# Ten halves per pass of the main loop in place of two, in a gated-delta-rule block with adaptive normalization and a mixture of experts

## The chip, the cores and the metric

The kernel runs on one core of one Trainium2 chip. The metric is the device time of one execution in microseconds, given as the median of several runs. Beside it stands one profiled execution of the kernel, whose trace has the start and duration of instructions on every engine: PE (matmul; PEld is its weight load), DVE, ACT, POOL, and SP, which here issues the transfers.

## The reference

One block of a transformer on x of shape 2 x 1024 x 256, in float32:

- A modulation from a vector c per batch (shift, scale and gate for each of two sublayers), and a layer norm with it.
- A gated delta rule with 16 query/key heads and 32 value heads of 128 channels. Projections to q, k, v, z; a causal convolution of four taps and SiLU on q, k and v; normalized q and k. In chunks along the sequence: a decay matrix from running sums of the gates, the inverse of a unit lower triangular matrix (I + M), and then a recurrence over the chunks with a 128 x 128 state for each value head. The output is normalized, multiplied by SiLU(z), and projected back to 256 channels.
- A second layer norm with modulation, and a mixture of eight experts (two chosen per token) with a shared one.

The reference's chunk is 64 tokens, the kernel's 128.

## The kernel before

The kernel has three blocks: preparation (layer norm, gates), the delta rule, and the experts. The change touches only the second.

The delta rule's work is cut into 32 halves, one for each query/key head and batch (`HALVES = HQK * BATCH`, 16 x 2). A head's weights are the same in its two halves; the batch picks the tokens. In each half the engines do two things at once, in an interleaved order that is written out by hand for every engine (`ORDER`):

- stage A of the half that comes next: projections (P, L686), convolution (conv, L1017 and L1022), transposes (R, K, V), products with k (KK), the block solve (D), and the three levels of the triangular inverse (X and M, L745 to L770, DVE's L1134 and L1144, POOL's L1261 and L1274);
- stage B of the present half: the recurrence over eight chunks (Ba, L783 and L784; Bb, L794; Bc, L803 and L805), the gate z (Z, L815), the transposes of the output (O) and its projection (Y, L832).

Tiles that pass from stage A to stage B have two copies, and a half uses them by its parity. Each engine runs its own instruction stream. All synchronization is by semaphores that only count up, so a wait compares with a number that grows from half to half. In the loop, that number is a register expression: the loop's counter r times a stride, plus a constant.

PE, DVE, ACT and POOL run through the halves in `run_halves`. A first half with stage A alone comes before the loop and two more come after it. The 30 halves between run in a loop, two to an iteration, of batch 0 and 1:

```
one(Half(0, -1, bb=False))
with eng.Fori(0, HALVES // 2 - 1) as r:
    one(Half(r, 0))
    one(Half(r, 1))
one(Half(HALVES // 2 - 1, 0))
one(Half(HALVES // 2 - 1, 1, a=False))
```

`one` issues the steps of the half in the engine's order, and then a drain of the engine that counts up `half_done`. SP has a loop of its own of the same 15 iterations. For each half it waits until all four engines have finished the half before (L640), and then issues the loads of the weights (wq, cw, col, wz, wo, L641 to L650). They are for the halves that follow. It then runs `blocks_step`: the traffic through DRAM that gathers the diagonal blocks for the solve and spreads their inverses (eight issues to Tw and eight to vT, L621), and at the end the load of the gate rows (gb, L654).

The helpers of class Half (`A`, `B`, `before`, `loads_a`, `loads_b`, `nth`) work out the count that a wait needs from r and the place b of the half in its iteration.

Of the kernel before, what the change touches and what calls it, by code (L numbers as in the profile page):

```python
# [40 lines left out]
GU = 8  # L41
NG = UNITS // GU
HALVES = HQK * BATCH
TAPS = 4
EPS_LN, EPS_RMS = 1e-5, 1e-6
C_T, C_X = 64.0, 4096.0
# [61 lines left out]
class Half:  # L108
# [14 lines left out]

    def A(self, per, k):

        return self.r * (2 * per) + ((self.b + 1) * per + k)

    def B(self, per, k):
        return self.r * (2 * per) + (self.b * per + k)

    def before(self):

        return self.r * 2 + (self.b + 1)

    def loads_a(self, per):

        return self.r * per + ((self.b + 1) // 2 + 1) * per

    def loads_b(self, per):
        return self.r * per + (self.b // 2 + 1) * per  # L140

    def bank(self, fill):
        return self.fill[fill] % 2
# [7 lines left out]
    def nth(self, fill):  # L151

        i = self.fill[fill] // 2 + 1
        if not self.later:
            return i
        return self.r * (2 * self.per_bank) + (self.bank_base + self.b * self.per_bank + i)


def blocks(t, s, g, part, odd):
# [6 lines left out]
def build(nc, d_x, d_wqkv, d_wz, d_wo, d_conv, d_wba, d_dt, d_alog, d_norm, d_c, d_wmod,  # L166
          d_gate, d_wg, d_wu, d_wd, d_cst, d_lmask, d_ipat, d_expert, d_lower, out):
    rows_dram = nc.dram_tensor("gate_rows", (HALVES, UNITS * CH), F32).ap()
    cols_dram = nc.dram_tensor("gate_columns", (HALVES, P, 2, UNITS), F32).ap()
    n_dram = nc.dram_tensor("n_rows", (UNITS, P + 1, P), F32).ap()  # L170
    t_dram = nc.dram_tensor("block_inverses", (2, 2, UNITS, NB_, BS, BS), F16).ap()
    with ExitStack() as keep:
# [104 lines left out]
        with ExitStack() as c1:  # L277
# [20 lines left out]
            rows = sb("rows", [P, 4, P], ctx=c1)  # L298
            colpack = sb("colpack", [P, 2, HALVES, UNITS], ctx=c1)
            cst1 = sb("cst1", [P, 2, P], ctx=c1)  # L300
# [142 lines left out]
        half_done = {e: sem(f"half_done_{e}") for e in ("pe", "act", "dve", "pool")}  # L443
        ld_w = [sem(f"weights_loaded{i}") for i in range(2)]
        ld_zo = [sem(f"zo_loaded{i}") for i in range(2)]
# [16 lines left out]
        s_nl = sem("n_low")  # L462
# [35 lines left out]
        with ExitStack() as c2:  # L498
# [32 lines left out]
            wq = [sb2(f"wq{i}", [P, KT, 4 * HD]) for i in range(2)]  # L531
            wz = [sb2(f"wz{i}", [P, KT, RATIO * HD]) for i in range(2)]
            wo = [sb2(f"wo{i}", [P, RATIO, DM]) for i in range(2)]
            cw = [sb2(f"cw{i}", [P, 4, TAPS]) for i in range(2)]
            col = [sb2(f"col{i}", [P, 2, UNITS]) for i in range(2)]
# [34 lines left out]
            def run_halves(eng, name, step, first=None):  # L570


                def one(h):
                    for s in h.steps(name):
                        step(h, s)
                    eng.drain().then_inc(half_done[name], 1)

                one(Half(0, -1, bb=False))
                with eng.Fori(0, HALVES // 2 - 1) as r:
                    one(Half(r, 0))  # L580
                    one(Half(r, 1))
                one(Half(HALVES // 2 - 1, 0))
                one(Half(HALVES // 2 - 1, 1, a=False))

            def constants(eng):

# [8 lines left out]
            @block.sync  # L595
            def _(sp):
                sp.dma_start(Tw[:].bitcast(mybir.dt.uint32).rearrange("p u i -> p (u i)")[:, 0:LV * 64],
                             d_lmask.rearrange("p l c -> p (l c)")).then_inc(s_mask, 16)
                sp.dma_start(Tw[:].rearrange("p u i -> p (u i)")[:, 512:512 + LV * 64],
                             d_ipat.rearrange("p l c -> p (l c)")).then_inc(s_mask, 16)  # L600
                def blocks_step(h):

                    for i in range(4):
                        sp.wait_ge(s_nscaled, h.A(4, i + 1))
                        sp.dma_start(n_dram[4 * i:4 * i + 4, 0:P, :].rearrange("u j i -> j u i"),
                                     gb[:, 4 * i:4 * i + 4, :]).then_inc(s_nst, 16)
                    sp.wait_ge(s_nst, h.A(64, 64))
                    sp.dma_start(NB[:].rearrange("p (k r) -> p k r", r=BS),
                                 bass.AP(n_dram.tensor, 0, [[BS * P + BS, UNITS * NB_], [P, BS], [1, BS]])
                                 ).then_inc(s_nblk, 16)  # L610
                    sp.wait_ge(s_wh, h.A(2, 2))
                    sp.dma_start(t_dram[0].rearrange("z u k r c -> (u k) z (r c)"), WH[:, 0].rearrange("p z r c -> p z (r c)")).then_inc(s_tst, 16)
                    sp.wait_ge(s_wt, h.A(1, 1))
                    sp.dma_start(t_dram[1].rearrange("z u k r c -> (u k) z (r c)"), WH[:, 1].rearrange("p z r c -> p z (r c)")).then_inc(s_ttst, 16)
                    for y_, (t, stored, landed) in enumerate(((T16, s_tst, s_t16), (TT16, s_ttst, s_tt16))):
                        sp.wait_ge(s_zero, h.A(2, y_ + 1))
                        waited_alone(sp)
                        sp.wait_ge(stored, h.A(16, 16))
                        for k in range(NB_):
                            at = slice(k * BS, (k + 1) * BS)  # L620
                            sp.dma_start(t[at].rearrange("r z u i -> r (z u) i")[:, :, at],  # L621
                                         t_dram[y_, :, :, k].rearrange("z u r c -> r (z u) c")).then_inc(landed, 16)

                for kh, b in ((0, 0), (0, 1)):
                    sp.dma_start(wq[b][:], d_wqkv[kh]).then_inc(ld_w[b], 16)
                    sp.dma_start(cw[b][:], d_conv[kh]).then_inc(ld_w[b], 16)
                    sp.dma_start(col[b][:], cols_dram[BATCH * kh + b]).then_inc(ld_w[b], 16)
                    if b == 0:
                        sp.dma_start(gb[:].rearrange("p u t -> p (u t)"),
                                     rows_dram[0].partition_broadcast(P)).then_inc(ld_gb, 16)  # L630
                        sp.dma_start(wz[b][:], d_wz[kh]).then_inc(ld_zo[b], 16)
                        sp.dma_start(wo[b][:], d_wo[kh]).then_inc(ld_zo[b], 16)
                blocks_step(Half(0, -1, bb=False))
                sp.wait_ge(s_nl, 4)
                sp.dma_start(gb[:].rearrange("p u t -> p (u t)"),
                             rows_dram[1].partition_broadcast(P)).then_inc(ld_gb, 16)
                with sp.Fori(0, HALVES // 2 - 1) as r:
                    for b in range(2):
                        for e in ("pe", "act", "dve", "pool"):
                            sp.wait_ge(half_done[e], r * 2 + (b + 1))  # L640
                        sp.dma_start(wq[b][:], d_wqkv[bass.ds(r + 1, 1)].rearrange("a p k n -> p (a k) n")  # L641
                                     ).then_inc(ld_w[b], 16)
                        sp.dma_start(cw[b][:], d_conv[bass.ds(r + 1, 1)].rearrange("a p i t -> p (a i) t")
                                     ).then_inc(ld_w[b], 16)
                        sp.dma_start(col[b][:], cols_dram[bass.ds(r * 2 + (b + 2), 1)].rearrange(
                            "a p z u -> p (a z) u")).then_inc(ld_w[b], 16)
                        kz = r + b
                        sp.dma_start(wz[1 - b][:], d_wz[bass.ds(kz, 1)].rearrange("a p k n -> p (a k) n")
                                     ).then_inc(ld_zo[1 - b], 16)
                        sp.dma_start(wo[1 - b][:], d_wo[bass.ds(kz, 1)].rearrange("a p k n -> p (a k) n")  # L650
                                     ).then_inc(ld_zo[1 - b], 16)
                        blocks_step(Half(r, b))
                        sp.wait_ge(s_nl, r * 8 + (b + 2) * 4)
                        sp.dma_start(gb[:].rearrange("p u t -> p (u t)"),  # L654
                                     rows_dram[bass.ds(r * 2 + (b + 2), 1)].rearrange("a n -> (a n)"
                                     ).partition_broadcast(P)).then_inc(ld_gb, 16)
                for e in ("pe", "act", "dve", "pool"):
                    sp.wait_ge(half_done[e], HALVES - 1)
                sp.dma_start(wz[1][:], d_wz[HALVES // 2 - 1]).then_inc(ld_zo[1], 16)
                sp.dma_start(wo[1][:], d_wo[HALVES // 2 - 1]).then_inc(ld_zo[1], 16)  # L660
                blocks_step(Half(HALVES // 2 - 1, 0))


            @block.tensor
# [888 lines left out]
```

## Time and profile before

| what | value |
|---|---|
| median of 3 runs | 3607.14 us (3599.48 to 3612.33) |
| profiled execution, its own time | 3609.0 us |
| span of the profiled execution, first to last instruction | 3607.4 us |
| granted PE clock, mean over the span | 0.903 of full speed |
| PE busy | 2937.7 us, 81% |
| DVE, ACT, POOL busy | 66%, 53%, 33% |
| main loop, 15 iterations of two halves | from 186.71 to 3039.69 us |

A busy share is the share of the span in which the engine worked on an instruction; waits, register work and branches count as idle. The granted clock is PE's, in parts of its full 2.4 GHz; it moves between that and 1.2 GHz.

### The profile page before, as it was taken

What the parts mean: (1) busy time and instruction counts of PE and PEld (TensorE: products, weight loads), DVE (VectorE), ACT (ScalarE), POOL (GpSimd) and SP (SyncE); (2) the same over time, 40 slices, a digit from 0 to 9 for tenths busy, and PEclk for the clock granted to TensorE, in tenths of its full rate; (3) what the DMA queues carried; (4) which work ended last, traced back from release to release, by engine and by line L of the source; (5) the groups of instructions that cost most, each with busy time, mean ns of one, the idle gap of its engine ahead of it and who ended that gap; (6) DMA issues with size and microseconds to landing.
All of it is one profiled execution on the core that took longest, in us unless ns stands there. A gap on an engine that the chain in (4) does not pass through costs nothing. (4 is left out here: it accounts for less than half of the span.)

```text
span 3607.4 us, 67592 instructions
## 1 busy us (share of the span) xinstructions
PE 2937.7 (81%) x22030; PEld 2051.7 (57%) x22030; DVE 2372.6 (66%) x5171; ACT 1900.2 (53%) x4529; POOL 1194.7 (33%) x1544
## 2 busy tenths in 40 slices
PE   5578888888887878887887878888888888768999
PEld 4356566656665656566665555665666566644343
DVE  3577777767677767676777777776767677533222
ACT  1366566656665656565665656665666566520010
POOL 0243334333333443344343334433333344300000
PEclk7699999989999999898999989998999899878999
DMA  1211111111111111111111111111111111120000
GB/s 50 66 44 44 44 42 33 43 42 44 40 41 39 44 45 44 45 44 43 33 44 44 44 44 38 36 43 42 44 40 41 39 44 38 20 88 0 6 6 12
DMA packets 461875, 142.28 MB, mean 39 GB/s; under 512 B 360089, under 2 KB 443289, under 8 KB 456628
## 3 DMA queue, kind: packets, MB, share of 16 engines
q1 hardware_dynamic: 461492, 137.43, 15.8%
q8 instruction: 209, 3.42, 0.4%
q14 instruction: 174, 1.43, 0.1%
HBM read 92.54 MB, written 44.83 MB: 38 GB/s over the span
## 5 line engine op out<-in xcount | busy, mean ns | idle before, releaser
L686 PE MATMUL pp<-hT,wq 128*128 128x512 f32 x1024 | 488.2, 616 | 22.9 <-DVE XI L1211 16.0
L1283 POOL TENSOR_SCALAR ff<-oss,rq 128x2 f32<-128x2 f32 x256 | 92.4, 361 | 881.2 <-ACT t L970 869.4
L1261 POOL TENSOR_TENSOR XI<-raw,XI 128x512 f16<-128x512 f32 x192 | 222.0, 1156 | 402.8 <-ACT XI L926 400.7
L783 PE MATMUL bk<-S,qk 128*128 128x256 f32 x512 | 190.1, 455 | 185.0 <-DVE S L1161 127.6
L686 PEld LDWEIGHTS pp<-hT,wq 128*128 128x128 f32 x1024 | 192.7, 198 | 238.0 <-issue 178.3
L1152 DVE SCALAR_TENSOR_TENSOR R<-bk,neg,vs 128x128 f32<-128x128 f32 x512 | 155.7, 346 | 258.0 <-PE bk L784 253.1
L794 PE MATMUL bk<-R,TT 128*128 128x128 f32 x1024 | 205.1, 333 | 103.9 <-ACT t L954 101.1
L815 PE MATMUL pp<-wz,hT 128*128 128x256 f32 x1024 | 273.7, 416 | 0.0
L794 PEld LDWEIGHTS bk<-R,TT 128*128 128x128 f32 x1024 | 170.8, 230 | 179.3 <-DVE R L1152 73.0
L954 ACT ACTIVATE t<-bk,eg 128x128 f32<-128x128 f32 x512 | 159.0, 361 | 214.7 <-DVE R L1152 214.7
L1181 DVE SCALAR_TENSOR_TENSOR on<-o,ff,zs 128x128 f32<-128x128 f32 x512 | 196.1, 429 | 113.1 <-POOL ff L1289 94.1
L863 ACT ACTIVATE raw<-pp 128x512 f32<-128x512 f32 x256 | 148.7, 593 | 229.5 <-PE pp L686 229.4
L717 PE MATMUL pp<-identity,vT 128*128 128x128 f32 x512 | 114.9, 385 | 178.9 <-ACT vT L868 178.9
L1022 DVE SCALAR_TENSOR_TENSOR qk<-raw,cw,qk 128x1024 f32<-128x1024 f32 x192 | 246.7, 1285 | 6.8
L1022 DVE SCALAR_TENSOR_TENSOR vT<-raw,cw,vT 128x1024 f32<-128x1024 f32 x192 | 246.7, 1285 | 6.8
L832 PE MATMUL pp<-onT,wo 128*128 128x512 f32 x512 | 249.6, 610 | 0.9 <-ACT onT L985 0.9
L783 PEld LDWEIGHTS bk<-S,qk 128*128 128x128 f32 x512 | 85.6, 204 | 259.0 <-DVE S L1161 181.2
L1134 DVE COPY_PREDICATED raw<-lmask,tx 128x512 f32<-128x512 uint8 x192 | 140.8, 733 | 127.1 <-issue 112.8
L815 PEld LDWEIGHTS pp<-wz,hT 128*128 128x128 f32 x1024 | 207.2, 213 | 28.1
L745 PEld LDWEIGHTS tx<-Tw,N 128*128 128x128 f16 x4608 | 187.9, 106 | 58.9 <-issue 48.0
L745 PE MATMUL tx<-Tw,N 128*128 128x64 f16 x4608 | 196.8, 204 | 15.5 <-DMA Tw<-block_inverses 12.2
L970 ACT ACTIVATE t<-o 128x128 f32<-128x128 f32 x512 | 152.7, 302 | 106.6 <-DVE o L1172 103.0
(214 smaller groups left out, 6935.5 us busy)
## 6 DMA issues: line engine op xcount, KB each, us to landing
gb<-gate_rows SPq DMA_DIRECT2D x32, 1024.0 KB, 6.1
n_rows<-gb SPq DMA_DIRECT2D x128, 256.0 KB, 2.3
wq<-in_wqkv SPq DMA_DIRECT2D x32, 512.0 KB, 3.2
wz<-in_wz SPq DMA_DIRECT2D x32, 256.0 KB, 3.2
wo<-in_wo SPq DMA_DIRECT2D x32, 256.0 KB, 4.0
block_inverses<-WH SPq DMA_DIRECT2D x64, 128.0 KB, 1.8
NB<-n_rows SPq DMA_DIRECT2D x32, 128.0 KB, 3.0
Tw<-block_inverses SPq DMA_DIRECT2D x256, 16.0 KB, 2.8
```

What stands on the lines that cost most here:

```text
L686: last = mm(ps[:], wq[a][:, kt, co:co + HD], hT[:, kt, at:at + BLK], start=(kt == 0), stop=(kt == KT - 1))
L745: last = mm(tx[g][:, u * 64:(u + 1) * 64], N16[:, n, g * GU + u, :], blocks(T16, size, g, t, 0)[:, u], start=(k == 0 and u == 0), stop=(k ...
L783: mm(bk[:, 0:256], qk[b][:, 1, c * CH:(c + 1) * CH], S[:], start=True, stop=True)
L794: last = mm(bk[:, r * HD:(r + 1) * HD], TT[b][:, 2 * c + r, :], R[:, r * HD:(r + 1) * HD], start=True, stop=True)
L815: last = mm(ps[:, j * 256:(j + 1) * 256], hT[:, kt, at:at + CH], wz[b][:, kt, :], start=(kt == 0), stop=(kt == KT - 1))
L832: last = mm(ps[:], wo[b][:, r, nt * P:(nt + 1) * P], onT[:, r, :], start=(r == 0), stop=(r == RATIO - 1))
L954: last = nc.scalar.activation(t1[c % 2][:, r * HD:(r + 1) * HD], bk[:, 256 + r * HD:256 + (r + 1) * HD], ACT.Copy, scale=eg[b][:, 2 * c + ...
L970: last = nc.scalar.activation(t1[c % 2][:, r * HD:(r + 1) * HD], o[c % 2][:, r * HD:(r + 1) * HD], ACT.Square, accum_out=oss[c % 2][:, r:r ...
L1022: v.scalar_tensor_tensor(t, raw[i % 2][:, k:k + SEQ], w[:, k:k + 1], t, ALU.mult, ALU.add).then_inc(s_conv, 1)
L1152: last = v.scalar_tensor_tensor(R[:, r * HD:(r + 1) * HD], bk[:, r * HD:(r + 1) * HD], neg[b][:, u:u + 1], vs[b][:, c, r, :], ALU.mult, AL ...
L1181: last = v.scalar_tensor_tensor(on[(c // 2) % 2][:, c % 2, r * HD:(r + 1) * HD], o[c % 2][:, r * HD:(r + 1) * HD], ff[c % 2][:, 2, r:r + 1 ...
L1261: g_.tensor_tensor(blocks(XI[l - 1], size, 0, 1, 0), XF[g].rearrange("p u (q e) -> p u q e", e=size), blocks(XI[l - 1], size, 0, 0, 0), AL ...
```

## The change

An iteration of the loop holds ten halves, and there are three iterations in place of 15. The 30 halves in the loop, and the ones before and after it, are the same, and so are each engine's instructions for a half and their order. Strides and constants in the counts follow: a stride is ten halves' worth of increments where it was two. SP's loop has the same ten halves; the buffer is picked by the half's parity i, and the number of the weights is worked out from r and b.

```diff
+ROUND = 10
+ROUNDS = (HALVES - 2) // ROUND
...
     def A(self, per, k):
-        return self.r * (2 * per) + ((self.b + 1) * per + k)
+        return self.r * (ROUND * per) + ((self.b + 1) * per + k)
...
     def before(self):
-        return self.r * 2 + (self.b + 1)
+        return self.r * ROUND + (self.b + 1)
...
     def loads_a(self, per):
-        return self.r * per + ((self.b + 1) // 2 + 1) * per
+        return self.r * (ROUND // 2 * per) + ((self.b + 1) // 2 + 1) * per
...
                 one(Half(0, -1, bb=False))
-                with eng.Fori(0, HALVES // 2 - 1) as r:
-                    one(Half(r, 0))
-                    one(Half(r, 1))
-                one(Half(HALVES // 2 - 1, 0))
-                one(Half(HALVES // 2 - 1, 1, a=False))
+                with eng.Fori(0, ROUNDS) as r:
+                    for b in range(ROUND):
+                        one(Half(r, b))
+                one(Half(ROUNDS, 0))
+                one(Half(ROUNDS, 1, a=False))
...
-                with sp.Fori(0, HALVES // 2 - 1) as r:
-                    for b in range(2):
+                with sp.Fori(0, ROUNDS) as r:
+                    for b in range(ROUND):
+                        i, k = b % 2, r * (ROUND // 2) + (b + 2) // 2
                         for e in ("pe", "act", "dve", "pool"):
-                            sp.wait_ge(half_done[e], r * 2 + (b + 1))
-                        sp.dma_start(wq[b][:], d_wqkv[bass.ds(r + 1, 1)].rearrange("a p k n -> p (a k) n")
-                                     ).then_inc(ld_w[b], 16)
+                            sp.wait_ge(half_done[e], r * ROUND + (b + 1))
+                        sp.dma_start(wq[i][:], d_wqkv[bass.ds(k, 1)].rearrange("a p k n -> p (a k) n")
+                                     ).then_inc(ld_w[i], 16)
...
                         blocks_step(Half(r, b))
-                        sp.wait_ge(s_nl, r * 8 + (b + 2) * 4)
+                        sp.wait_ge(s_nl, r * (4 * ROUND) + (b + 2) * 4)
...
-                blocks_step(Half(HALVES // 2 - 1, 0))
+                blocks_step(Half(ROUNDS, 0))
```

## Rows read from the trace of the kernel before

**Rows 1.** The page: span, and busy time with share and instructions of each engine.

```profile
span 3607.4 us, 67592 instructions
...
PE 2937.7 (81%) x22030; PEld 2051.7 (57%) x22030; DVE 2372.6 (66%) x5171; ACT 1900.2 (53%) x4529; POOL 1194.7 (33%) x1544
```

**Rows 2.** Stretches, 14 halves behind a taken branch: length, busy (instructions), PE clock.

```profile
372.32:469.33 97.01, 79.12 (x657) 57.77 (x655) 69.33 (x154) 57.44 (x139) 37.47 (x49) 0.91 0.18 41
...
2086.04:2184.86 98.82, 79.93 (x657) 57.91 (x656) 68.99 (x154) 57.56 (x139) 37.34 (x49) 0.90 0.18 41
...
sum 1360.54, PE 1104.39 PEld 805.88 DVE 970.25 ACT 805.27 POOL 524.22; mean PE 78.89 PEld 57.56 DVE 69.30 ACT 57.52 POOL 37.44
```

**Rows 3.** The same for the 14 halves entered without a branch.

```profile
469.33:563.55 94.22, 79.55 (x657) 59.03 (x656) 69.22 (x154) 57.61 (x139) 37.92 (x49) 0.89 0.18 42
...
2184.86:2277.15 92.29, 75.18 (x657) 55.17 (x655) 68.98 (x154) 57.44 (x139) 37.54 (x49) 0.96 0.18 43
...
2947.57:3039.69 92.12, 76.76 (x657) 56.68 (x656) 69.50 (x154) 57.72 (x139) 36.92 (x49) 0.93 0.19 43
sum 1306.83, PE 1091.61 PEld 807.99 DVE 969.09 ACT 806.57 POOL 520.49; mean PE 77.97 PEld 57.71 DVE 69.22 ACT 57.61 POOL 37.18
```

**Rows 4.** Timeline at a seam with a branch: start, duration, [idle before <- releaser].

```profile
756.06 0.37 SPq L641 DMA_DIRECT2D wq<-in_wqkv  x1
...
758.82 1.22 PE L783 MATMUL bk<-S,qk 128*128 128x256 f32 x2 [3.74 <-issue]
...
759.03 1.28 ACT L879 ACT_TABLE_LOAD   x1 [3.31 <-issue]
```

**Rows 5.** Timeline at the next seam, without a branch.

```profile
852.13 0.69 PE L783 MATMUL bk<-S,qk 128*128 128x256 f32 x2
...
852.94 1.28 ACT L879 ACT_TABLE_LOAD   x1 [0.29 <-issue]
```

**Rows 6.** Waits over the span: us in total, times, longest.

```profile
PE bk L783 <- issue: 55.8, 16, 4.2
```

**Rows 7.** DMA queues in 752 to 762 us (branch), then 849 to 859: packets, MB.

```profile
q8 instruction: 2, 0.03, 1.3%
q14 instruction: 4, 0.03, 1.2%
...
q8 instruction: 1, 0.02, 0.7%
```

**Rows 8.** PE's timeline behind a seam with a branch, then behind one without.

```profile
567.65 1.22 PE L783 MATMUL bk<-S,qk 128*128 128x256 f32 x2 [3.71 <-issue]
...
573.68 0.61 PE L794 MATMUL bk<-R,TT 128*128 128x128 f32 x4
...
661.00 0.69 PE L783 MATMUL bk<-S,qk 128*128 128x256 f32 x2
...
665.39 0.61 PE L794 MATMUL bk<-R,TT 128*128 128x128 f32 x4
```

**Rows 9.** Stretches of 11.55 us behind a seam with a branch, and without.

```profile
564.00:575.55 11.55, 7.90 (x20) 4.48 (x21) 5.56 (x19) 5.04 (x12) 0.59 (x1) 0.85 0.32 99
...
660.95:672.50 11.55, 9.31 (x30) 5.15 (x30) 9.64 (x24) 7.51 (x16) 0.58 (x1) 1.00 0.29 94
```

**Rows 10.** Stretches: the loop's first two halves, and the half behind its exit.

```profile
186.71:278.49 91.78, 75.52 (x655) 55.29 (x656) 68.93 (x153) 57.45 (x139) 36.51 (x49) 0.94 0.19 43
278.49:372.32 93.83, 78.24 (x657) 57.75 (x656) 69.03 (x154) 57.49 (x139) 36.90 (x49) 0.91 0.18 42
3039.69:3134.02 94.33, 79.03 (x657) 59.01 (x656) 69.01 (x154) 57.77 (x139) 36.82 (x49) 0.89 0.13 25
```

**Rows 11.** Timelines of SP in an early and a later half, and of POOL.

```profile
245.99 4.04 SPq L621 DMA_DIRECT2D Tw<-block_inverses  x8
...
911.05 4.05 SPq L621 DMA_DIRECT2D Tw<-block_inverses  x8
...
772.68 0.27 POOL L1283 TENSOR_SCALAR ff<-oss,rq 128x2 f32<-128x2 f32 x1 [16.96 <-ACT t L970]
```

More of the change, by code:

```diff
@@ L124, in A @@
     def A(self, per, k):
-        return self.r * (2 * per) + ((self.b + 1) * per + k)
+        return self.r * (ROUND * per) + ((self.b + 1) * per + k)
     def B(self, per, k):
-        return self.r * (2 * per) + (self.b * per + k)
+        return self.r * (ROUND * per) + (self.b * per + k)
     def before(self):
-        return self.r * 2 + (self.b + 1)
+        return self.r * ROUND + (self.b + 1)
     def loads_a(self, per):
-        return self.r * per + ((self.b + 1) // 2 + 1) * per
+        return self.r * (ROUND // 2 * per) + ((self.b + 1) // 2 + 1) * per
     def loads_b(self, per):
-        return self.r * per + (self.b // 2 + 1) * per
+        return self.r * (ROUND // 2 * per) + (self.b // 2 + 1) * per
     def bank(self, fill):
@@ L155, in nth @@
             return i
-        return self.r * (2 * self.per_bank) + (self.bank_base + self.b * self.per_bank + i)
+        return self.r * (ROUND * self.per_bank) + (self.bank_base + self.b * self.per_bank + i)
 def blocks(t, s, g, part, odd):
@@ L636, in _ @@
                              rows_dram[1].partition_broadcast(P)).then_inc(ld_gb, 16)
-                with sp.Fori(0, HALVES // 2 - 1) as r:
-                    for b in range(2):
+                with sp.Fori(0, ROUNDS) as r:
+                    for b in range(ROUND):
+                        i, k = b % 2, r * (ROUND // 2) + (b + 2) // 2
                         for e in ("pe", "act", "dve", "pool"):
-                            sp.wait_ge(half_done[e], r * 2 + (b + 1))
-                        sp.dma_start(wq[b][:], d_wqkv[bass.ds(r + 1, 1)].rearrange("a p k n -> p (a k) n")
-                                     ).then_inc(ld_w[b], 16)
[L643 to L651, printed above, removed]
@@ new lines, in _ @@
+                            sp.wait_ge(half_done[e], r * ROUND + (b + 1))
+                        sp.dma_start(wq[i][:], d_wqkv[bass.ds(k, 1)].rearrange("a p k n -> p (a k) n")
+                                     ).then_inc(ld_w[i], 16)
+                        sp.dma_start(cw[i][:], d_conv[bass.ds(k, 1)].rearrange("a p i t -> p (a i) t")
+                                     ).then_inc(ld_w[i], 16)
+                        sp.dma_start(col[i][:], cols_dram[bass.ds(r * ROUND + (b + 2), 1)].rearrange(
+                            "a p z u -> p (a z) u")).then_inc(ld_w[i], 16)
@@ L652, in _ @@
+                        kz = r * (ROUND // 2) + (b + 1) // 2
+                        sp.dma_start(wz[1 - i][:], d_wz[bass.ds(kz, 1)].rearrange("a p k n -> p (a k) n")
+                                     ).then_inc(ld_zo[1 - i], 16)
+                        sp.dma_start(wo[1 - i][:], d_wo[bass.ds(kz, 1)].rearrange("a p k n -> p (a k) n")
+                                     ).then_inc(ld_zo[1 - i], 16)
                         blocks_step(Half(r, b))
-                        sp.wait_ge(s_nl, r * 8 + (b + 2) * 4)
+                        sp.wait_ge(s_nl, r * (4 * ROUND) + (b + 2) * 4)
@@ L654, in _ @@
                         sp.dma_start(gb[:].rearrange("p u t -> p (u t)"),
-                                     rows_dram[bass.ds(r * 2 + (b + 2), 1)].rearrange("a n -> (a n)"
+                                     rows_dram[bass.ds(r * ROUND + (b + 2), 1)].rearrange("a n -> (a n)"
                                      ).partition_broadcast(P)).then_inc(ld_gb, 16)
```

## The prediction

> **What bounds the kernel now.** I read the profile from the whole to the seam. The page first: PE is busy for 2937.7 of 3607.4 us [rows 1], so nothing else is near the bound, yet PE also stands idle for almost a fifth of the span, and the question is whether any of that idle time lies where the change acts. The change acts at the ends of halves, so I then cut the main loop into halves. The cuts are at the drain that closes each half on PE. Two calls of the view by stretches give 14 halves that PE enters over the loop's taken branch and 14 that it enters in straight line from the half before (r, 0 to r, 1). Both kinds issue the same 657 matmuls with PE's own work in the same order. The branched ones take 1360.54 us together, 97.18 each, the straight ones 1306.83 us, 93.35 each [rows 2, 3]. The difference is 3.84 us a half, 53.7 us over the loop, and this is where the reader should look.
>
> What fills it is seen in the timeline at one seam of each kind. At the branch PE's first matmul of the new half (L783) comes after 3.74 us of idle time, and ACT's first instruction (L879) after 3.31 us; both are put down to "issue", that is, to nothing that the profile sees them wait for [rows 4]. At the straight seam the same matmul starts at 852.13 with no idle time, and ACT waits 0.29 us [rows 5]. The waits of the first steps are the same in the two halves, so it isn't a wait for a semaphore. SP's first load of the half goes out at 756.06, inside the gap, and so it is not the cause either: SP waits for all four compute engines to have finished the old half, and it is off and running 2.7 us before PE [rows 4]. Over the whole run PE lost 55.8 us to "issue" ahead of L783, the longest 4.2 us [rows 6]; the 14 taken branches are nearly all of it, some 3.9 us each. In these microseconds the instruction queues move two packets (q8) and four (q14); around the straight seam they move one (q8) and none [rows 7]. I read the gap as engines that fetch their code anew after jumping back.
>
> **What the change does, part by part.** *Taken branches.* Fifteen iterations take 14 branches back; three take 2. Twelve go. By the means of the two kinds of half that is 12 x 3.84 = 46 us. By the gap alone it is 12 x (3.9 - 0.1) = 46 us as well.
>
> *What comes after the gap.* The two readings agree, but that agreement is partly an accident of PE's clock, and so I do not stop there. From the first L783 to the first L794 PE takes 573.68 - 567.65 = 6.03 us in a branched half and 665.39 - 661.00 = 4.39 us in a straight one, 1.64 us more [rows 8]. The reason is the clock: over 11.55 us behind the same two seams it is granted at 0.85 with a branch and at 1.00 without, and PE is busy 7.9 and 9.3 us [rows 9]. After the gap PE runs for a while at the lower of its two levels, 1.2 GHz. So a branched half without its gap and its slow start would take 97.18 - 3.84 - 1.64 = 91.7 us if all of the slow start is on the path, and 93.3 us if none of it is. I take the middle, 92.5 us. That is also close to the short kind of straight half: these are of two kinds, 8 at about 94.2 us with a granted clock of 0.89, and 6 at 92.1 to 92.3 us at 0.93 to 0.96 [rows 3]. The 12 halves then give 12 x (97.18 - 92.5) = 56 us. The other 14 straight halves I leave at their mean.
>
> *The clock in a longer straight run* is the unknown. In the kernel before, each straight half of the loop follows a branched one, and where PE's clock falls within it is set by that. With five times as long a run the mixture can come out otherwise. Bounds from the rows: if all 26 straight halves are of the long kind, the loop's 28 halves take 26 x 94.2 + 2 x 97.2 = 2643.6 us against 1360.54 + 1306.83 = 2667.4, a gain of 24 us; if all are short at 92.2, 2591.6 us, a gain of 76 us. The trace has straight halves behind straight ones at the loop's ends: the loop's first iteration has 91.78 and then 93.83 us, and the last straight half of the loop, 92.12, is followed over the loop's exit by 94.33 [rows 3, 10]. So both kinds do occur in a row, and neither excludes the other. This is why I stay with 56 us, between the ends.
>
> *SP and POOL.* Their bodies grow fivefold as well. At a branch they pay little now: SP issues inside PE's gap, and POOL's first instruction of a half waits 16.96 us for ACT [rows 4, 11]. If they too fetch at the two remaining branches, at ACT's 3.31 us each, POOL's wait covers it, and SP's loads are for the half after; without that cover it is 2 x 3.3 = 7 us. Straight-line code that they have not run before they pass without a hitch: in SP's first pass through the body its eight issues to Tw take 4.04 us, in a later one 4.05 us [rows 11]. I put this at nothing.
>
> *Registers and addresses.* Waits still compare with a multiple of r plus a constant; only the constants differ. The trace's groups hold no row for this arithmetic. Its bound from below is nothing; from above, if each of the 26 straight seams came to cost as much as ACT's 0.29 us of issue [rows 5], 8 us. I take nothing, as the straight seam on PE has no idle time in front of it. The half itself, its transfers and the code outside the loop stay as they are.
>
> **Sum.** The profiled execution takes 3609.0 us for its span of 3607.4; it lies 1.9 us above the median of the runs, 3607.1. The span's 3607.4 less 56, with 1.6 around it, makes 3553 us, and the median of the runs by the same step 3551. I forecast 3552 us, 1.5% faster.
>
> **Rivals.** *The clock takes half of it back.* Long straight halves throughout, or a few worse: the worst branched half, 98.82 us, is 95 us without its gap [rows 2], and 26 of these with two branched halves would be 26 x 95.0 + 194.4 = 2664 us, no gain at all. For it: short halves were followed by long ones in both pairs above. Against it: 6 of 14 straight halves are short, and the branched ones without their gap look nearer to short. It gives 3575 to 3596 us, about the all-long bound of 3607 - 24 = 3583.
>
> *The branch itself is cheap, and nothing moves.* If the 3.7 us were due to something that every second half has anyway, the gap would stay where it is, and only the branch instruction would be saved. The seam's own rows speak against it: PE's and ACT's first steps are the same in both kinds of half, with the same waits, and the loop's exit, a seam of the same half (r, 1) with no branch taken, leads into a half of 94.33 us and not 97 [rows 10]. The time would be 3606.
>
> The Trainium skill, Advanced Engine Details and Errata, section Control Flow Timing, prices a compare-and-branch at about 108 ns. By that price alone 12 branches would be worth an estimated 1.3 us, and the time would be 3606 us. This trace disagrees: the seam with the branch has 3.74 us of idle PE where the other has none.
>
> *Slower: straight-line fetching that stalls.* SP's and POOL's bodies are short enough now to go round without a fetch that shows; at ten halves they stream all the time. If POOL lost ACT's 3.31 us once a half at a place on the path (its ff steps, for which DVE waits), 30 halves would lose 99 us against 56 won: 3650 us. It decides from 56 / 30 = 1.9 us a half. Against it stand SP's even issue times in its first pass, and the first iteration, new code for every engine, whose halves of 91.78 and 93.83 us are no longer than later ones [rows 10, 11].
>
> The Trainium skill, Runtime: NRT & Kernel Launch, section Instruction fetch mechanics, says that fetching in sequence is mostly hidden, while a taken branch out of the small window of loaded code stalls. By that rule the third rival gives no loss in sequence; the trace agrees at PE's straight seams, and for SP and POOL beyond the first pass no run here shows it yet.
>
> **How the numbers follow.** Forecast (a mixture of both kinds of straight half, 3530 to 3574): 0.70. More of the short kind than that, below 3530: 0.06. The clock takes half back, 3575 to 3596: 0.16. Little or nothing moves, by the worst halves or the cheap branch: 0.05. Slower: 0.03. A measurement here can tell about 0.3%, or 11 us, from no change. Faster is 0.70 + 0.06 + 0.16 = 0.92, same 0.05, slower 0.03. The range reaches down to the all-short bound, 3607 - 76 = 3531, and a little below, 3528, and up to the all-long bound of 3583.
>
> **What would show it.** PE's issue time ahead of L783 should fall from 55.8 us to some 8 to 10, with two gaps of 3.7 to 4.2 us, at the ends of the 10th and 20th half of the loop. Halves between should last 92 to 94.4 us with a granted clock of 0.89 to 0.96; if many last 95 or more at full issue, the clock has taken the gain. q8 should move a dozen or more packets fewer. ACT's wait by "issue" at L879 should fall along with PE's. The forecast is wrong if gaps of some microseconds appear on POOL or SP in mid-half with DVE waiting behind them, or if PE keeps a gap at the seams inside the long body.

## The result, and the profile after

| | before | after |
|---|---|---|
| median | 3606.9 us, 4 runs (3599.5 to 3612.3) | 3566.6 us, 4 runs (3560.2 to 3570.5) |
| ratio after / before | | 0.9884, 95% interval 0.9863 to 0.9904 |
| span of the profiled execution | 3607.4 us | 3565.8 us |
| 28 halves, the loop's third to its last | 2667.4 us | 2622.8 us |

The kernel became 1.2% faster; the forecast was 1.5% (3552 us), with a range that holds the measured time. The loop gave 44.6 us in the profiled executions and the rest of the program took 3.0 us more.

The page of the kernel after, for [rows 1], and its instruction queues (packets, MB, share of the DMA):

```profile
span 3565.8 us, 67256 instructions
...
PE 2901.8 (81%) x22030; PEld 2025.0 (57%) x22030; DVE 2377.3 (67%) x5171; ACT 1897.5 (53%) x4529; POOL 1191.6 (33%) x1544
...
q8 instruction: 183, 3.00, 0.4%
q14 instruction: 172, 1.41, 0.1%
```

The two waits that show the branch are PE's at the seam (L786, which was L783; for [rows 6]) and ACT's (L882, which was L879):

```profile
PE bk L786 <- issue: 8.5, 4, 4.0
```

```profile
  issue: 15.3, 31
```

In the kernel before, ACT's wait (total, times, longest) and the queue q8 read:

```profile
ACT L879 <- issue: 51.8, 31, 3.8
...
q8 instruction: 209, 3.42, 0.4%
```

PE's went from 55.8 to 8.5 us, and two gaps are left, of 3.96 and 3.77 us. So the branch did what the prediction said. But the loop is not the row of 92 to 94 us halves that was hoped for. Below are the stretches of five neighbouring halves, the 7th to the 11th of the loop (length, busy time of PE, PEld, DVE, ACT and POOL, granted clock, and the DMA's share and GB/s); the last is behind a taken branch. Then come three sums: the 20 straight halves that show nothing unusual, the six that do, and all 28.

```profile
741.38:833.58 92.20, 75.25 (x657) 55.24 (x656) 69.01 (x154) 57.43 (x139) 37.56 (x49) 0.96 0.19 43
833.58:929.97 96.39, 78.06 (x657) 56.98 (x656) 70.67 (x154) 57.44 (x139) 37.32 (x49) 0.93 0.18 41
929.97:1026.22 96.25, 79.97 (x657) 58.90 (x656) 71.09 (x154) 57.52 (x139) 36.09 (x49) 0.89 0.18 41
1026.22:1120.38 94.16, 79.35 (x657) 59.11 (x656) 69.24 (x154) 57.71 (x139) 36.74 (x49) 0.89 0.18 42
1120.38:1217.38 97.00, 78.90 (x657) 57.74 (x656) 69.44 (x154) 57.55 (x139) 37.46 (x49) 0.91 0.18 42
...
sum 1851.15, PE 1527.32 PEld 1124.76 DVE 1380.13 ACT 1149.43 POOL 745.11; mean PE 76.37 PEld 56.24 DVE 69.01 ACT 57.47 POOL 37.26
...
sum 577.73, PE 473.74 PEld 347.41 DVE 425.19 ACT 344.90 POOL 220.15; mean PE 78.96 PEld 57.90 DVE 70.87 ACT 57.48 POOL 36.69
...
sum 2622.78, PE 2158.98 PEld 1587.66 DVE 1944.16 ACT 1609.38 POOL 1040.21; mean PE 77.11 PEld 56.70 DVE 69.43 ACT 57.48 POOL 37.15
```

The 20 last 1851.15 / 20 = 92.56 us each. The six last 577.73 / 6 = 96.29 us, as long as a half behind a branch, and there is no gap at their seams. They are the 8th and 9th half of the iteration in all three iterations, to within 0.2 us the same each time. Their DVE is busy 70.9 us where the others' is busy 69.0. That is the clue: a thing that returns with the place in the code, and it shows on DVE.

DVE's timeline through the block solve (NB to WH) in the 7th half, then in the 8th, and one line of the 9th:

```profile
789.44 0.49 DVE L1078 TENSOR_SCALAR NB<-NB 128x256 f32<-128x256 f32 x1
...
790.05 0.17 DVE L1084 COPY W<-NB 128x8 f32<-128x8 f32 x1
790.26 0.17 DVE L1088 TENSOR_TENSOR PR<-NB,W 128x8 f32<-128x8 f32 x1
...
791.88 0.46 DVE L1115 TENSOR_TENSOR PR<-W,XR 128x64 f32<-128x64 f32 x2
...
796.96 0.29 DVE L1126 TENSOR_SCALAR WH<-W 128x256 f16<-128x256 f32 x1
797.29 0.43 DVE L1128 SCALAR_TENSOR_TENSOR WH<-W,WH 128x256 f16<-128x256 f32 x1
...
881.71 0.49 DVE L1078 TENSOR_SCALAR NB<-NB 128x256 f32<-128x256 f32 x1
...
882.32 0.17 DVE L1084 COPY W<-NB 128x8 f32<-128x8 f32 x1
882.69 0.17 DVE L1088 TENSOR_TENSOR PR<-NB,W 128x8 f32<-128x8 f32 x1 [0.20 <-DVE W L1084]
...
884.31 1.42 DVE L1115 TENSOR_TENSOR PR<-W,XR 128x64 f32<-128x64 f32 x2
...
890.25 1.63 DVE L1126 TENSOR_SCALAR WH<-W 128x256 f16<-128x256 f32 x1
891.92 0.42 DVE L1128 SCALAR_TENSOR_TENSOR WH<-W,WH 128x256 f16<-128x256 f32 x1
...
980.81 0.17 DVE L1098 TENSOR_TENSOR W<-W,PR 128x8 f32<-128x8 f32 x1 [0.28 <-DVE PR L1094]
```

POOL's timeline at the same places:

```profile
792.17 3.09 POOL L1240 TENSOR_TENSOR N<-gb,N 128x512 f16<-128x512 f32 x2
...
797.90 1.80 POOL L1253 MEMSET vT<- 128x2048 f32 x1
...
884.39 2.36 POOL L1240 TENSOR_TENSOR N<-gb,N 128x512 f16<-128x512 f32 x2
...
889.93 1.80 POOL L1253 MEMSET vT<- 128x2048 f32 x1 [0.29 <-PE pp L720]
```

Read the two side by side. From the first to the last instruction the solve takes 797.72 - 789.44 = 8.28 us in the 7th half and 892.34 - 881.71 = 10.63 us in the 8th. Near its start DVE stands idle for 0.20 us between L1084 and L1088, which it does not in the 7th half. With DVE that little later, the second of its two small products L1115 starts at 884.49, behind POOL's L1240 at 884.39, where in the 7th half it starts at 792.06, ahead of 792.17; and the pair takes 1.42 us, not 0.46. After that the two engines pass each other differently, and L1126 starts 0.32 us behind POOL's memset and takes 1.63 us, not 0.29: it ends at 891.88, just behind the memset's end at 891.73. In the 9th half the same happens with an idle 0.28 us a few instructions further on: the pair L1115 takes 2.43 us there, and L1126 1.23.

What becomes of 2.4 us on DVE, in PE's timeline and clock (7th half, then 8th):

```profile
798.28 0.70 PE L786 MATMUL bk<-S,qk 128*128 128x256 f32 x2 [0.77 <-DVE S L1164]
...
892.91 1.22 PE L786 MATMUL bk<-S,qk 128*128 128x256 f32 x2 [3.14 <-DVE S L1164]
```

```profile
796.00:815.00 19.00, 14.21 (x128) 11.89 (x127) 9.10 (x24) 10.50 (x32) 9.54 (x15) 0.91 0.44 84
...
889.00:908.00 19.00, 13.02 (x69) 10.17 (x68) 8.33 (x19) 8.11 (x25) 5.61 (x7) 0.73 0.43 83
```

PE waits 3.14 us for the state S, which DVE makes behind the solve, and runs part of the time behind it at the lower clock: over these 19 us the granted clock is 0.73 of full, and 0.91 in the half before. So 0.2 us at one place becomes 2.4 us on DVE and 4.2 us of the half.

**Theories.** A: a boundary between two blocks of DVE's code costs DVE 0.2 to 0.28 us wherever it falls. A half of DVE's code is a little under two blocks of 128 instructions: the trace has 250 or 251 in a half, register work and waits included, and the two late places lie 256 apart. So the boundary moves through the half by a few instructions from half to half. In the 8th and 9th it stands in the solve. B: POOL or SP, which now stream their code, are late. C: PE's clock alone makes these halves long.

### The profile page after: what moved, and what is told of

It reads as the page before. It is cut to its first block and busy times, and to the rows that moved or that the text cites. A ratio compares the mean times of both kernels' runs of the same rounds, so it can differ in the third digit from the quotient of the medians.

```text
span 3565.8 us, 67256 instructions
## 1 busy us (share of the span) xinstructions
PE 2901.8 (81%) x22030; PEld 2025.0 (57%) x22030; DVE 2377.3 (67%) x5171; ACT 1897.5 (53%) x4529; POOL 1191.6 (33%) x1544
## 3 DMA queue, kind: packets, MB, share of 16 engines
q14 instruction: 172, 1.41, 0.1%
## 5 line engine op out<-in xcount | busy, mean ns | idle before, releaser
L689 PE MATMUL pp<-hT,wq 128*128 128x512 f32 x1024 | 480.9, 608 | 21.3 <-DVE XI L1214 16.0
L786 PE MATMUL bk<-S,qk 128*128 128x256 f32 x512 | 184.2, 442 | 164.2 <-DVE S L1164 152.8
L797 PE MATMUL bk<-R,TT 128*128 128x128 f32 x1024 | 196.4, 322 | 108.8 <-ACT t L957 106.9
L1184 DVE SCALAR_TENSOR_TENSOR on<-o,ff,zs 128x128 f32<-128x128 f32 x512 | 187.8, 413 | 113.8 <-POOL ff L1292 93.0
L786 PEld LDWEIGHTS bk<-S,qk 128*128 128x128 f32 x512 | 84.0, 200 | 239.6 <-DVE S L1164 208.1
L966 ACT ACTIVATE yl<-bk,slc 128x128 f32<-128x128 f32 x512 | 159.2, 362 | 91.2 <-PE bk L797 91.0
```

Source lines behind the costliest of these rows:

```text
L689: last = mm(ps[:], wq[a][:, kt, co:co + HD], hT[:, kt, at:at + BLK], start=(kt == 0), stop=(kt == KT - 1))
L786: mm(bk[:, 0:256], qk[b][:, 1, c * CH:(c + 1) * CH], S[:], start=True, stop=True)
L797: last = mm(bk[:, r * HD:(r + 1) * HD], TT[b][:, 2 * c + r, :], R[:, r * HD:(r + 1) * HD], start=True, stop=True)
L966: last = nc.scalar.activation(t[:, r * HD:(r + 1) * HD], bk[:, r * HD:(r + 1) * HD], ACT.Copy, scale=k[:, 2 * c + r:2 * c + r + 1])
L1184: last = v.scalar_tensor_tensor(on[(c // 2) % 2][:, c % 2, r * HD:(r + 1) * HD], o[c % 2][:, r * HD:(r + 1) * HD], ff[c % 2][:, 2, r:r + 1 ...
```

## The experiments

All ten kernels compute the whole reference; where one adds work, it is named. Ratios are to the kernel before, run beside them on the same chip.

| run | what | median, us | ratio (95%) |
|---|---|---|---|
| e1_dve24 | ten halves, 24 memsets on DVE ahead | 3537.5 | 0.9783 (0.9767 to 0.9800) |
| e2_dve128 | ten halves, 128 memsets on DVE ahead | 3570.4 | 0.9872 (0.9856 to 0.9889) |
| e3_before_dve90 | two halves, 90 memsets on DVE ahead | 3719.3 | 1.0285 (1.0267 to 1.0302) |
| e4_pool24 | ten halves, 24 memsets on POOL ahead | 3569.2 | 0.9870 (0.9854 to 0.9887) |
| e5_six | six halves per iteration | 3548.2 | 0.9817 (0.9783 to 0.9850) |
| e6_three10 | ten on PE, ACT, DVE only | 3565.3 | 0.9868 (0.9837 to 0.9899) |
| e7_two10 | ten on SP, POOL only | 3598.7 | 0.9950 (0.9936 to 0.9964) |
| e8_pe10 | ten on PE only | 3581.6 | 0.9919 (0.9895 to 0.9943) |
| e10_thirty256 | thirty halves, DVE's code held at 256 | 3520.7 | 0.9740 (0.9709 to 0.9770) |
| e11_pool10 | ten on POOL only | 3599.4 | 0.9969 (0.9957 to 0.9981) |

**Where the code stands.** Four kernels move code by adding instructions ahead of the halves and do nothing else; a line number is then one or more higher than in the kernel they start from.

```diff
+                for j in range(24):
+                    last = v.memset(pad[:, j:j + 1], 0.0)
+                last.then_inc(s_init, 1)
                 dve.wait_ge(s_mask, 32)
```

> The changed kernel with 24 one-column memsets added on DVE ahead of its wait for the masks; they write a tile of their own, and the rest is the same. Theory A (a boundary between two blocks of DVE's code falls into the block solve of the 8th and 9th half of each iteration; DVE comes 0.2 to 0.28 us late there, meets POOL's work differently, and the solve takes 10.6 to 10.9 us instead of 8.3): moved by 24 instructions, the boundary lies ahead of the solve in every half of the loop. The six halves of 96.2 to 96.4 us become 92 to 94 us, no solve in the loop takes over 9.1 us, and the time falls by some 6 x 3.6 = 22 us to about 3545 us. Theory B (POOL or SP, which now stream their code, come late in those halves) and theory C (PE's clock alone makes them long): six halves at 96.3 us in the same places, about 3567 to 3569 us.

> As the run with 24, but with 128 such memsets on DVE. Theory A, if a block holds 128 instructions (the two late places lie 256 DVE instructions apart in the trace, and the packets of q14 are 8.2 KB): the boundary is back in the same place, the 8th and 9th half of each iteration are long again at 96.2 to 96.4 us, and the time is that of the changed kernel plus what the memsets cost at the start, up to 8 us: 3567 to 3575 us. Rival (any delay or any added instruction on DVE cures it, by another start against POOL or the clock): no long halves there, 3545 to 3553 us.

The 8th and 9th half of the first iteration with 24 memsets, and its 28 halves:

```profile
833.49:925.69 92.20, 76.76 (x657) 56.66 (x656) 69.52 (x154) 57.80 (x139) 37.05 (x49) 0.93 0.18 43
925.69:1017.74 92.05, 76.72 (x657) 56.72 (x656) 69.53 (x154) 57.75 (x139) 37.04 (x49) 0.93 0.18 43
...
sum 2594.05, PE 2137.02 PEld 1570.71 DVE 1937.69 ACT 1613.40 POOL 1045.74; mean PE 76.32 PEld 56.10 DVE 69.20 ACT 57.62 POOL 37.35
```

The same two halves with 128:

```profile
838.59:934.96 96.37, 78.03 (x657) 56.97 (x655) 70.63 (x154) 57.44 (x139) 37.31 (x49) 0.93 0.18 41
934.96:1031.22 96.26, 79.98 (x657) 58.90 (x656) 71.09 (x154) 57.53 (x139) 36.11 (x49) 0.89 0.17 41
```

With 24 more instructions the long halves are gone and the loop takes 2594.1 us, 28.7 less; with 128 they are back in the same place and as long as before. Both went as theory A said (the first by some 7 us better). More instructions on DVE don't help as such; 24 and 128 both fit a block of 128. The trace of the changed kernel fits it too. The queue q14 moves packets of 8.2 KB (1.41 MB in 172), and at each of the 19 places of an iteration that lie a multiple of 128 DVE instructions from the late ones, such a packet starts within 2 us, in all three iterations. But DVE's idle time is longer than in the other halves, by 0.17 to 0.37 us, at only four of the 19: the two in the solve, and two ahead of it in the 3rd and the 5th half, which last 90.3 to 92.4 us. So a boundary alone does not make a half long; one inside the solve does.

The two shapes of the solve that take part, in DVE's groups (count, busy us, mean ns), in the changed kernel and then with 24:

```profile
L1115 DVE TENSOR_TENSOR PR<-W,XR 128x64 f32<-128x64 f32 x64 | 23.4, 407 | 1.1
...
L1126 DVE TENSOR_SCALAR WH<-W 128x256 f16<-128x256 f32 x32 | 16.2, 507 | 1.1
```

```profile
L1116 DVE TENSOR_TENSOR PR<-W,XR 128x64 f32<-128x64 f32 x64 | 14.6, 269 | 1.1
...
L1127 DVE TENSOR_SCALAR WH<-W 128x256 f16<-128x256 f32 x32 | 9.4, 294 | 1.1
```

> The kernel before, loop of two halves, with 90 such memsets on DVE, counted so that a block boundary falls 4 instructions into the solve of the first half of an iteration and 9 to 10 into that of the second, where the changed kernel has it in its 8th and 9th half. Theory A: all 30 halves of the loop get a solve of 10.6 to 10.9 us and last 2 to 4 us longer, so 60 to 120 us more: 3667 to 3727 us. Theories B and C: nothing but the memsets, up to 6 us: 3607 to 3613 us.

Two halves of an iteration with the kernel before and 90 memsets, and the sum of its 28:

```profile
383.67:484.05 100.38, 80.65 (x657) 58.54 (x655) 71.97 (x154) 57.63 (x139) 36.99 (x49) 0.90 0.17 40
484.05:581.76 97.71, 81.31 (x657) 60.00 (x656) 71.58 (x154) 57.66 (x139) 37.55 (x49) 0.88 0.17 40
...
sum 2768.20, PE 2250.62 PEld 1649.87 DVE 2004.64 ACT 1614.80 POOL 1032.33; mean PE 80.38 PEld 58.92 DVE 71.59 ACT 57.67 POOL 36.87
```

This is the strongest test, since the fault is made where there was none. The loop's 28 halves take 2768.2 us where those of [rows 2, 3] take 2667.4, 100.8 / 28 = 3.6 us more each. L1124, the line that was L1123 in the kernel before, takes 1643 ns on average over its 32 times, where with 24 memsets it takes 294:

```profile
L1124 DVE TENSOR_SCALAR WH<-W 128x256 f16<-128x256 f32 x32 | 52.6, 1643 | 1.1
```

> The changed kernel with 24 one-column memsets on POOL ahead of its halves, DVE as it was. Theory A: nothing changes in the loop, the long halves stay the 8th and 9th of each iteration at 96.2 to 96.4 us, about 3567 us, plus up to 3 us at the start. Theory B (POOL's streamed code is late): the long halves move or go, 3545 us if they go.

Moving POOL's code leaves the long halves where they were (8th half of the first iteration):

```profile
838.09:934.40 96.31, 77.95 (x657) 56.90 (x655) 70.62 (x154) 57.43 (x139) 37.12 (x49) 0.93 0.18 41
```

Theories B and C fall with these four: neither has a reason to follow the place of DVE's code. SP's code was not moved, but e6 below leaves SP and POOL their loop of two, and the 8th half still lasts 96.35 us.

**Another number of halves.**

```diff
-ROUND = 10
+ROUND = 6
```

> Six halves per iteration, five iterations, no padding: 4 taken branches where the change has 2 and the kernel before 14. Theory A (a branch costs some 4.7 us a time, and the boundary of DVE's code reaches the block solve only in the 8th and 9th half of an iteration, which do not exist here): 4 halves of 97 us and 24 of 92.25 us, the mean of the unbranched halves of the padded kernel: 2602 us for the 28 halves against 2623 with ten, so some 21 us below the changed kernel: 0.983 of the kernel before. Rival (only the number of branches counts): two more branches than with ten halves make it some 9 us slower than the changed kernel: 0.991 of the kernel before.

The sum of the 28 halves is 2604.4 us, for a forecast of 2602:

```profile
sum 2604.44, PE 2142.01 PEld 1573.43 DVE 1933.59 ACT 1610.00 POOL 1045.35; mean PE 76.50 PEld 56.19 DVE 69.06 ACT 57.50 POOL 37.33
```

Four taken branches are faster than two, because an iteration of six ends ahead of the two bad places. The rival's 0.991 lies outside the interval.

**Which engine's branch.** The counts were given a number of halves of their own for each engine, so that a loop can be lengthened on some engines alone.

```diff
+RND = {'pe': 10, 'act': 10, 'dve': 10, 'pool': 2, 'sp': 2}
...
-                with eng.Fori(0, ROUNDS) as r:
-                    for b in range(ROUND):
-                        one(Half(r, b))
+                n = RND[name]
+                with eng.Fori(0, (HALVES - 2) // n) as r:
+                    for b in range(n):
+                        one(Half(r, b, n))
```

> Ten halves per iteration on PE, ACT and DVE; SP and POOL keep a loop of two. Theory A (the gap at the branch is that of PE, ACT and DVE, and SP's and POOL's part of the change is worth nothing either way): as the changed kernel, 0.987 to 0.989 of before, with the long halves in the same places. Rival (what SP or POOL lose by streaming ten halves, or win at their branches, counts): it differs from the changed kernel by over 0.3%, and the long halves may be gone.

It can't be told from the changed kernel (0.9868 and 0.9884, overlapping intervals), and the long halves are in their places. So on top of the other three, SP's and POOL's part of the change is worth nothing that shows.

> The other part alone: ten halves per iteration on SP and POOL, two on PE, ACT and DVE. Theory A: as the kernel before, 0.998 to 1.002 of it, with a gap on PE at each of the 14 branches. Rival (SP's or POOL's branches hold the others up): part of the gain, 0.99 to 0.997; or (their streaming costs) slower than 1.003.

Here theory A missed by a little: 0.995, and no more than 0.9964 by the interval. All 14 gaps are there (3.8 to 4.4 us), and no solve is long. The sums of the 14 branched and the 14 straight halves of this kernel:

```profile
sum 1356.06, PE 1094.56 PEld 796.81 DVE 968.04 ACT 805.93 POOL 524.45; mean PE 78.18 PEld 56.92 DVE 69.15 ACT 57.57 POOL 37.46
...
sum 1301.51, PE 1078.38 PEld 795.02 DVE 968.22 ACT 805.29 POOL 520.32; mean PE 77.03 PEld 56.79 DVE 69.16 ACT 57.52 POOL 37.17
```

Both are some 5 us below those of [rows 2, 3], which were not taken beside them. I asked POOL alone about it:

> Ten halves per iteration on POOL alone; the others keep a loop of two. It parts the 0.5% that ten halves on SP and POOL together gained. If that is POOL's: 0.994 to 0.996 of before again. If it is SP's: 0.998 to 1.002. In both cases PE keeps a gap of 3.7 to 4.4 us at 14 seams, and no solve takes over 9.1 us.

0.9969, between the two answers, with an interval that overlaps that of e7. The sum of its 28 halves:

```profile
sum 2657.50, PE 2170.66 PEld 1588.66 DVE 1935.96 ACT 1612.82 POOL 1047.26; mean PE 77.52 PEld 56.74 DVE 69.14 ACT 57.60 POOL 37.40
```

In e7 the same 28 take 1356.06 + 1301.51 = 2657.57 us, and the medians of the two, 3599.4 and 3598.7 us, agree as well. Their ratios differ by the kernel before, which took 3608.7 us on the one chip and 3617.4 on the other. So no share of SP shows, and the gain of 0.3 to 0.5% is POOL's; by what a longer loop on POOL helps stays open. In the full change it does not show (e6).

> Ten halves per iteration on PE alone; ACT, DVE, POOL and SP keep a loop of two. Theory A (PE's own gap sets the loss, and ACT's and DVE's 3 us at the branch hide behind PE's first projections): PE's gap goes at 12 of 14 seams and the halves there shorten from 97.2 to 92 to 93 us: 0.983 to 0.987 of before. Theory D (each of PE, ACT and DVE holds the half up on its own, since ACT's first activations and DVE's decay and convolution come 3 us late): PE waits for them a few us later, the halves there stay at 95 to 97 us, and the time is 0.993 to 1.000 of before.

0.9919 lies between the two theories. At a seam where PE goes straight and ACT and DVE jump, the timeline reads:

```profile
374.11 0.69 PE L788 MATMUL bk<-S,qk 128*128 128x256 f32 x2
...
377.12 0.61 DVE L1157 SCALAR_TENSOR_TENSOR R<-bk,neg,vs 128x128 f32<-128x128 f32 x2 [3.20 <-issue]
...
377.72 1.28 ACT L884 ACT_TABLE_LOAD   x1 [3.09 <-issue]
```

PE starts without a gap, and DVE and ACT now show the 3.1 to 3.2 us of "issue" that stood behind PE's before. The half after it:

```profile
373.61:468.41 94.80, 77.41 (x657) 56.93 (x656) 69.33 (x154) 57.35 (x139) 36.59 (x49) 0.93 0.18 42
```

Ten of the 12 such halves take 94.7 to 94.8 us and two 96.9. Against 97.18 before and 92.56 without any branch, PE's jump is worth about 2.4 us of the 4.6, and ACT's and DVE's the other 2.2. So PE's jump costs time on top of theirs. ACT and DVE were not parted from each other, and PE's jump was not tried alone.

**The version that the results point to.** No branch at all, and DVE's boundary held still.

```diff
-ROUND = 10
+ROUND = 30
...
                     for b in range(ROUND):
+                        if name == "dve":
+                            for j in range(6 - b % 2):
+                                nc.vector.memset(pad[:, 6 * b + j:6 * b + j + 1], 0.0)
                         one(Half(r, b))
```

> All 30 halves in one iteration, so no taken branch, and DVE gets 5 or 6 one-column memsets ahead of each half, alternately, so that its code for a half is 256 instructions long and a boundary keeps its place, some 34 instructions ahead of the solve, in every half. Theory A: no gap over 0.4 us at a seam, no solve over 9.1 us; 28 halves of 92.25 us are 2583 us against 2594 in the padded kernel with ten, so some 11 us below it: 0.975 of the kernel before. Rival (in so long a run of straight code fetching falls behind, or the memsets lie on the path with 0.3 us a half): 0.978 or above.

```profile
sum 2580.82, PE 2107.31 PEld 1550.17 DVE 1936.03 ACT 1608.61 POOL 1049.75; mean PE 75.26 PEld 55.36 DVE 69.14 ACT 57.45 POOL 37.49
```

The 28 halves take 2580.8 us, 92.2 each, and the kernel runs at 0.974 of before: the fastest of all, and 165 added memsets cost nothing that can be seen. Its halves are also the most even: 26 of the 28 last between 91.1 and 93.0 us. Thirty halves without the memsets were not run, so what the memsets alone are worth here is not shown.

## Why the prediction was right, and where its sum was off

*Twelve branches, 3.8 us of gap each.* Right. PE's issue time at the seam was forecast at 8 to 10 us and is 8.5; q8 was to lose a dozen packets or more and lost 26 (209 to 183); ACT's issue at L882 fell from 51.8 to 15.3 us. The seams inside the long body have no gap. But the prediction put the 4.7 us that it took off a half down to PE, to its gap and its slow start. By e8 PE's jump is worth some 2.4 us of that, and 2.2 go with the jumps of ACT and DVE. The sum came out because the change lengthens the body on all of them; on PE alone it would have given about half.

*The rest of a half without its gap and its slow start.* Right in kind, and the size a little low. The forecast gave 12 halves 92.5 us and left 14 at 93.35; the 20 straight halves that nothing disturbs take 92.56. The mixture of the two kinds, which was called the unknown, thus came out better: 14 x (93.35 - 92.56) = 11 us to the good.

*The step that failed* is that straight code passes "without a hitch". It was put at nothing from SP's issues in its first pass, and DVE was not looked at. At most places a block boundary leaves no trace in the time of the half, but in six halves of the changed kernel it falls into the solve, where DVE stands idle for 0.20 or 0.28 us, and they last 96.29 us: 6 x (96.29 - 92.56) = 22 us lost. The forecast's loop was 12 x 92.5 + 14 x 93.35 + 2 x 97.18 = 2611 us; the measured one is 2623, and 22 - 11 = 11 explains the 12 between; the other 3 us of the miss are those that the rest of the program took more. That the two errors have opposite signs is luck. With the boundary moved (e1) the loop takes 2594 us, and its gain, 2667 - 2594 = 73 us, is close to the forecast's upper bound of 76, which is that of short halves throughout.

*Rivals.* The cheap branch fell with the first row of the waits. The slower rival had the right kind of mechanism, a stall in streamed code at a place that matters, but named the wrong engines, POOL and SP, and had it in all 30 halves, where it came in six, on DVE. The clock did not take back the gain by itself. Halves of 95 us or more were to be the sign that it had; six came, and moving DVE's code took them away. That the lower clock enlarged the loss on DVE from 2.4 to some 4 us is read from the rows of the 8th half; no run shows it apart.

## What to carry to other kernels

Compare the iterations of a loop with each other at their seams first: a wait put down to "issue" on several engines at once, at every taken branch, is worth its length and a little more, and a longer body takes it away on each engine that shows it. Then compare the halves inside the longer body: if some are long at the same place in every iteration, look for 0.2 us of idle time that the profile puts down to the engine's own instruction before, where other halves have none, and for an instruction behind it that became long beside another engine's. Code can be moved by a few cheap instructions ahead of the loop, and the place at which an engine's code stands can be worth tens of microseconds (22 to 29 us here, and 101 us lost in e3).

## What the runs showed of the hardware that was not expected

DVE's code comes in blocks of 128 instructions, as far as these runs can tell: moved by 24 the late places went, moved by 128 they came back, and with 90 in the kernel before all 30 halves became long, as counted. A packet of 8.2 KB on q14 goes with each of the 19 boundaries of an iteration. Crossing one cost DVE 0.20 and 0.28 us in the two places in the solve, and nothing that shows at 15 others.

POOL's short body was not held up at its branch. In the kernel before, POOL runs 235 instructions, waits and register work included, from one taken branch to the next, and goes on 0.19 to 0.23 us after it. ACT runs 430 and DVE 509, and they go on after 2.6 to 3.7 us.

DVE's L1126, which reads and writes SBUF alone, took 0.29 us by itself and 1.63 us when it started 0.32 us behind a POOL memset of 1.80 us; it ended 0.15 us after it. That DVE and GpSimd (POOL) share a pair of SBUF ports, which the instruction that starts first holds to its end while the other waits, is what the Trainium skill says in SBUF — State Buffer, section SBUF: two separate sides; of DVE's instructions it names those in a two-port mode, and those with two SBUF inputs against a GpSimd one that reads SBUF. The trace agrees with it in these numbers, but not everywhere: in the 7th half L1126 took its 0.29 us (796.96 to 797.25) within a POOL instruction, L1289, that ran from 796.43 to 797.29. That the ports are the reason is not shown by a run here.

A PE that had waited 3.14 us for the state was granted 0.73 of its full clock in the 19 us around it, where it had 0.91 after a wait of 0.77 us. In these rows a late engine beside PE is paid twice.
